# Stack rows six partitions apart with constant rows first, and the q bias ahead of the first projection, in an eight-core attention and state-space layer

**Profiler page.** One profiled execution on the slowest core, in us unless ns is written; L12 is line 12 of the kernel. 1 busy time (PEld: TensorE's weight loads), 2 busy tenths in 40 slices (PEclk: granted clock), 3 DMA queues, 4 the chain that ended last, 5 costly groups with the idle time before them and its releaser, 6 DMA issues.

```text
span 131.2 us, 1982 instructions; the slowest of 8 cores (128.1 to 131.2 us)
## 1 busy us (share of the span) xinstructions
PE 109.9 (84%) x696; PEld 79.9 (61%) x699; DVE 81.7 (62%) x186; ACT 52.6 (40%) x106; POOL 40.0 (30%) x57
## 2 busy tenths in 40 slices
PE   5749999990798879899789989778899999899840
PEld 2149999990286334445347555555777899799520
DVE  2197354720657998979678589226698348637762
ACT  4153437774006410867757845163713042020200
POOL 6058305100004400200001993000745754570220
PEclk9999999999757756999999999999999999999997
DMA  3993058999999991000000000000000000000102
GB/s 81 172 309 88 18 103 141 105 114 115 127 117 117 196 383 37 5 4 2 4 5 4 0 0 5 0 0 0 0 0 0 7 0 2 0 0 0 54 26 80
DMA packets 6905, 7.95 MB, mean 61 GB/s; under 512 B 1486, under 2 KB 4880, under 8 KB 6896
## 3 DMA queue, kind: packets, MB, share of 16 engines
q1 hardware_dynamic: 6688, 7.44, 31.5%
q0 software_dynamic: 208, 0.40, 2.8%
HBM read 4.03 MB, written 0.52 MB: 35 GB/s over the span
## 4 chain that ended last, share of the span: by engine, by line
PE 55%; DVE 15%; DMA 10%; issue 8%; ACT 5%; SPq 3%; POOLq 1%; POOL 1%; DVEq 0%; ACTq 0%
PE x_bank L391 7%; PE o_bank L480 6%; DMA k_stack<-minus_rows 6%; PE o_bank L373 6%; DVE row_max L940 6%; PE x_bank L373 5%; PE m_bank L447 5%; PE s_bank L467 4%; DMA x2t<-in_x2t 4%; PE m_bank L373 3%; PE o_bank L524 3%; PE m_bank L524 3%; PE s_bank L373 2%; SPq L302 2%; ACT probs L752 1%
## 5 line engine op out<-in xcount | busy, mean ns | idle before, releaser
L940 DVE TENSOR_REDUCE row_max<-m_bank 128x2 f32<-128x512 f32 x32 | 21.2, 688 | 11.5 <-PE m_bank L447 11.3
L752 ACT ACTIVATE probs<-s_bank 128x512 f32<-128x512 f32 x32 | 18.3, 597 | 16.5 <-PE s_bank L467 16.2
L447 PE MATMUL m_bank<-k_stack,q_stack 97*128 97x256 bf16 x64 | 15.1, 325 | 6.7 <-DMA k_stack<-minus_rows 3.8
L447 PEld LDWEIGHTS m_bank<-k_stack,q_stack 97*128 97x128 bf16 x64 | 5.0, 108 | 16.0 <-DVE row_max L940 9.4
L467 PE MATMUL s_bank<-q_stack,k_stack 100*128 100x256 bf16 x64 | 11.7, 273 | 0.9 <-ACT probs L752 0.7
L480 PE MATMUL o_bank<-probs,v_ones 128*32 128x256 f32 x128 | 8.6, 385 | 1.6 <-ACT probs L752 1.6
L1315 POOL TENSOR_TENSOR state_in<-far_in,mod_n 128x512 f32<-128x512 f32 (+1 forms) x4 | 4.6, 1166 | 12.0 <-DVE mod_n L1014 12.0
L467 PEld LDWEIGHTS s_bank<-q_stack,k_stack 100*128 100x128 bf16 x64 | 5.4, 99 | 4.6 <-ACT probs L752 2.9
L1324 POOL TENSOR_TENSOR qk_room<-qk_room 128x448 f32<-128x448 f32 (+2 forms) x6 | 5.9, 979 | 7.5 <-DVE qk_room L1043 7.3
L412 PE MATMUL o_bank<-warm 128*128 128x512 bf16 x15 | 5.7, 545 | 1.5 <-DVE warm L1103 1.4
L1294 POOL TENSOR_TENSOR far_in<-consts,sp 128x768 f32<-128x768 f32 x1 | 1.5, 1490 | 17.5 <-DVE sp L1147 17.5
(11 more groups left out here) (297 smaller groups left out, 288.8 us busy)
## 6 DMA issues: line engine op xcount, KB each, us to landing
q_stack<-qk_room SPq DMA_DIRECT2D x12, 128.0 KB, 6.3
k_stack<-qk_room SPq DMA_DIRECT2D x9, 128.0 KB, 9.7
x2t<-in_x2t SPq DMA_DIRECT2D x2, 256.0 KB, 5.6
xt<-in_xt SPq DMA_DIRECT2D x2, 256.0 KB, 6.1
wg<-in_wg SPq DMA_DIRECT2D x1, 512.0 KB
out<-result SPq DMA_DIRECT2D x2, 256.0 KB, 2.0
k_stack<-qk_room POOLq DMA_DIRECT2D x3, 128.0 KB, 5.8
soma_room<-in_wq SPq DMA_DIRECT2D x1, 256.0 KB, 3.0
```

The costliest lines, as they stand in the source:

```text
L447: last = mm(dst[:, T * t:T * t + T], q_stack[b][rows, slot(h), blk(t)], k_stack[b][rows, slot(h), :], start=True, stop=True)
L752: fn(probs[:, h % 8, :, :], halves(bank_of[f"a{h}", b]), ACT.Exp).then_inc(probs_ready.sem, 1)
L940: v.reduce_max(row_max[b][:, :, h], halves(bank_of[f"m{h}", b]), AX.X).then_inc(max_ready.sem, 1)
```

**Starting point.**

- time, median of 3 runs (lowest to highest): 132.72 us (132.07 to 133.11)
- span of the profiled execution, slowest core: 131.2 us
- spans of the 8 cores: 128.1 to 131.2 us
- busy PE, DVE, ACT, POOL: 109.9, 81.7, 52.6, 40.0 us
- chain that ended last, by engine: PE 55%, DVE 15%, DMA 10%, issue 8%
- in it: PE x_bank L391, DMA k_stack<-minus_rows: 7%, 6% of the span
- DMA to landing: q_stack<-qk_room, 128 KB each, x12: 6.3 us (median)
- DMA to landing: k_stack<-qk_room, 128 KB each, x9: 9.7 us (median)
- DMA rate, third slice of 40 (loads from HBM): 309 GB/s

**Task.**

```python
query = seq2 + b_self
key = jnp.concatenate([seq1 + b_prev, seq2 + b_self], 1)
q = (query @ Wq + bq)...          # 16 heads of 16
k = (key @ Wk + bk)...
score_prev = jnp.einsum('bhqd,bhkd->bhqk', q, k[:, :, :l1]) * SCALE
score_self = (q * k[:, :, l1:]).sum(-1, keepdims=True) * SCALE
score_prev = jnp.where(mask[:, None, None, :], score_prev, -jnp.inf)
weights = softmax(concatenate([score_prev, score_self], -1))
attn = weights[..., :-1] @ v[:, :, :l1] + weights[..., -1:] * v[:, :, l1:]
x = x + attn @ Wo + bo
...
# second layer: gates, causal averages with 16 time constants, a layer norm
x = x + layer2(x)
```

**Change tried.** The six copies of a stack lie interleaved instead of one behind the other: copy `at` takes the partitions `at`, `at + 6`, `at + 12` and so on, not `16 * at` to `16 * at + 15`. The constant rows of both items are issued ahead of all parts, once GpSimd has made the mask rows, which it now does behind the memsets of v_ones and the rest of wk. On TensorE the product for the q bias moves ahead of the first projection, with 7 fillers before it and 5 behind it (10 before), and the product for the k bias moves ahead of the first k projection. VectorE makes the rest of wq straight behind its cut, and adds the q bias before it takes up item 1.

```diff
--- before.py
+++ after.py
@@ -45,9 +45,9 @@
 
 DVE_BIAS, DVE_EXP, DVE_BLEND, DVE_NEAR, DVE_DONE = 6, 11, 16, 22, 24
 ACT_EXP = 7
-POOL_ROWS, POOL_VALUES, POOL_FAR = 4, 8, 11
-
-WARM = 10
+POOL_VALUES, POOL_ROWS, POOL_FAR = 6, 8, 11
+
+WARM, WARM_LATER = 7, 5
 
 FILLING = 6
 
@@ -299,7 +299,7 @@
                 wait(eng, ready[n], b, 1)
                 for at, pairs in enumerate(PARTS):
                     if pairs[side] == n:
-                        eng.dma_start(stack[b][DH * at:DH * at + DH, :, :], part[b][n]).then_inc(done[b], 16)
+                        eng.dma_start(stack[b][at:MASK_ROW:len(PARTS), :, :], part[b][n]).then_inc(done[b], 16)
 
         @block.sync
         def _(sp_eng):
@@ -327,8 +327,6 @@
 
             def other_rows(b):
 
-                if b == 0:
-                    sp_eng.wait_ge(set_pool, POOL_ROWS)
                 same_rows(q_stack[b], MASK_ROW, one_row[:, :], stack_consts)
                 same_rows(k_stack[b], TOP_ROW, minus_rows[:, :], stack_consts)
                 same_rows(k_stack[b], MASK_ROW, mask_rows[b:b + 1, :], mask_stacked[b])
@@ -339,10 +337,11 @@
                 dst = q_stack[b][TOP_ROW:TOP_ROW + NPARTS, :, :].rearrange("r (h e) t -> r h e t", e=NB)[:, :, e, :]
                 sp_eng.dma_start(dst, top_t[b][:, e, :]).then_inc(max_stacked[e][b], 16)
 
+            sp_eng.wait_ge(set_pool, POOL_ROWS)
             other_rows(0)
+            other_rows(1)
             stack_parts(sp_eng, 0, q_part, q_stack, (q_high, q_mid, q_low), q_stacked, 0)
             stack_parts(sp_eng, 0, k_part, k_stack, (k_high, k_mid, k_low), k_stacked, 1, (1, 2))
-            other_rows(1)
             stack_parts(sp_eng, 1, q_part, q_stack, (q_high, q_mid, q_low), q_stacked, 0)
             stack_parts(sp_eng, 1, k_part, k_stack, (k_high, k_mid, k_low), k_stacked, 1)
             for name, dst in loads_rest:
@@ -584,17 +583,19 @@
             pe.wait_ge(set_dve, 1)
             for _ in range(WARM):
                 keep_warm(o_bank[1])
+            pe.wait_ge(loaded_cols, 16)
+            pe.wait_ge(loaded_wq, 16)
+            bias_product("bias_q", wq, COLS["b_self"], 1)
+            for _ in range(WARM_LATER):
+                keep_warm(o_bank[1])
             pe.wait_ge(wq_copied, 1)
             pe.wait_ge(wq_rested, 1)
             q_of(0)
-            pe.wait_ge(loaded_cols, 16)
-            pe.wait_ge(loaded_wq, 16)
-            bias_product("bias_q", wq, COLS["b_self"], 1)
+            pe.wait_ge(loaded_wk, 16)
+            bias_product("bias_k", wk, COLS["b_self"], 2)
             pe.wait_ge(wk_copied, 1)
             pe.wait_ge(wk_rested, 1)
             k_of(0)
-            pe.wait_ge(loaded_wk, 16)
-            bias_product("bias_k", wk, COLS["b_self"], 2)
             q_of(1)
             k_of(1)
             split_product("ks", pe_ks, 0, wk_parts, x2_parts[0])
@@ -1105,15 +1106,18 @@
             step(v.scalar_tensor_tensor(sp_t[:, :], taus, -1.0, taus, ALU.mult, ALU.min))
             dve.wait_ge(loaded_wq, 16)
             cut(wq_bits[ALL], wq[ALL], wq_cut)
+            rest(wq_parts[1][ALL], wq[ALL], wq_bits[ALL], wq_cut, wq_rested)
             dve.wait_ge(x2_in[0], 16)
             cut(x2_bits[ALL], x2t[0][ALL], x2_cut[0])
-            rest(wq_parts[1][ALL], wq[ALL], wq_bits[ALL], wq_cut, wq_rested)
             rest(x2_parts[0][1][ALL], x2t[0][ALL], x2_bits[ALL], x2_cut[0], x2_rested[0])
             dve.wait_ge(loaded_wk, 16)
             cut(wk_bits[ALL], wk[ALL], wk_cut)
             dve.wait_ge(x_in[0], 16)
             cut(x_bits[ALL], xt[0][ALL], x_cut[0])
             rest(x_parts[0][1][ALL], xt[0][ALL], x_bits[ALL], x_cut[0], x_rested[0])
+            dve.wait_ge(set_pe, 1)
+            step(v.tensor_tensor(bias_q[:, :], bank_of["bias_q", 0][:, 0:2], cols[:, 0:2], ALU.add))
+            step(v.tensor_scalar(bias_q[:, :], bias_q[:, :], SCALE, None, ALU.mult))
             dve.wait_ge(x2_in[1], 16)
             dve.wait_ge(x2_copied[0], 1)
             cut(x2_bits[ALL], x2t[1][ALL], x2_cut[1])
@@ -1121,9 +1125,6 @@
             dve.wait_ge(x_in[1], 16)
             dve.wait_ge(x_copied[0], 1)
             cut(x_bits[ALL], xt[1][ALL], x_cut[1])
-            dve.wait_ge(set_pe, 1)
-            step(v.tensor_tensor(bias_q[:, :], bank_of["bias_q", 0][:, 0:2], cols[:, 0:2], ALU.add))
-            step(v.tensor_scalar(bias_q[:, :], bias_q[:, :], SCALE, None, ALU.mult))
             rest(x_parts[1][1][ALL], xt[1][ALL], x_bits[ALL], x_cut[1], x_rested[1])
             dve.wait_ge(loaded_wv, 16)
             cut(wv_bits[ALL], wv[ALL], wv_cut)
@@ -1271,20 +1272,20 @@
             load(lens_i[:, :], "lens", loaded_mask)
             step(g.memset(one_row[:, :], 1.0))
             step(g.memset(minus_rows[:, :], -1.0))
+            for b in range(B):
+                step(g.memset(v_ones[b][:, :, :, DH:32], 0.0))
+                step(g.memset(v_ones[b][:, :, :, DH:DH + 1], 1.0))
+            assert done[0] == POOL_VALUES
+
+            def rest(dst, whole, bits, after, done_):
+                pool.wait_ge(after, 1)
+                g.tensor_tensor(dst[:, :, :], whole[:, :, :], bits[:, :, :], ALU.subtract).then_inc(done_, 1)
+
+            rest(wk_parts[1], wk, wk_bits, wk_cut, wk_rested)
             pool.wait_ge(loaded_mask, 32)
             step(g.tensor_copy(lens[:, :], lens_i[:, :]))
             step(g.tensor_scalar(mask_rows[:, :], iota_k[:, :], lens[:, 0:1], MASKED, ALU.is_ge, ALU.mult))
             assert done[0] == POOL_ROWS
-
-            def rest(dst, whole, bits, after, done_):
-                pool.wait_ge(after, 1)
-                g.tensor_tensor(dst[:, :, :], whole[:, :, :], bits[:, :, :], ALU.subtract).then_inc(done_, 1)
-
-            rest(wk_parts[1], wk, wk_bits, wk_cut, wk_rested)
-            for b in range(B):
-                step(g.memset(v_ones[b][:, :, :, DH:32], 0.0))
-                step(g.memset(v_ones[b][:, :, :, DH:DH + 1], 1.0))
-            assert done[0] == POOL_VALUES
             rest(wv_parts[1], wv, wv_bits, wv_cut, wv_rested)
             stack_parts(pool, 0, k_part, k_stack, (k_high, k_mid, k_low), [k_high_stacked], 1, (0,))
             step(g.memset(minus_half[:, :], -0.5))
```

**Outcome.** The kernel now needs 5.0% less time.

The changed kernel takes 125.96 us (median; 125.37 to 126.40) against 132.52 us before: a ratio of 0.950, 95% interval 0.946 to 0.954, or 6.6 us less.

The account below looks back on a forecast made before the run. The prediction took the kernel, where the change acts, to be bound by the copies into the stacks. It summed 132.7 - 5.0 (earlier row maxima) - 1.0 (clock) = 126.7 us, range 123.5 to 130.3.

Parts of the forecast that it names:

- the rate at which the DMAs write the stacks: Copies into the stacks: 16 destination rows spread over 96 partitions should be written faster than 16 neighbours; loads reach 309 GB/s, copies 114.
- the constant rows, issued first, help by themselves only until the parts of item 0 have landed: Copy queue before the row maxima: moving constant rows forward helps only until item 0's parts, just ahead of them, have landed.
- the parts come some 3 us earlier: VectorE: with the k bias product ahead of the k projection, its 2.84 us wait goes and parts come some 3 us earlier.
- TensorE's own work then decides: Before the row maxima: TensorE's work, ending at about 29.7 us, ends 1 to 2 us earlier without its waits.
- The term of 5.0 us: Start of the first row maxima: from 33.46 us to 28.5 us, a gain of 5.0 us, mostly kept.
- the clock may stay up, worth another 1 us: After the row maxima start: without the idle stretch before it, the granted clock of 0.74 may stay up, worth 1 us.
- the first projection's start hardly moves: TensorE's first projection: its start at 8.43 us hardly moves, as the fillers end there.
- The way to a slower time: Stack copies: spread rows written no faster and the block of constants costing 1.1 us give 133.8 us; chance of slower 0.04.

**Why the prediction was right, and which of its steps missed.**

The prediction said 126.7 us (a gain of 5 us by an earlier start of the row maxima and 1 us by a higher clock) and 125.96 was measured, within its range.

**The main cause is the rate at which the DMAs write the stacks.** A copy of 128 KB goes to 16 rows. With these in 16 neighbouring partitions the DMA engines were full (a share near or above 1 in the profile) at 110 to 144 GB/s between 20.5 and 26 us, over all cores of the four kernels that have them so; with the rows six partitions apart the changed kernel's slowest core had 248 GB/s there. The rows of the kernel before and of the changed kernel, for that stretch (length, busy PE, PEld, DVE, ACT, POOL, granted clock, DMA share, GB/s):

```profile
20.50:26.00 5.50, 5.50 (x49) 5.50 (x47) 3.53 (x6) 3.83 (x8) 2.12 (x5) 1.00 1.05 140
...
20.50:26.00 5.50, 5.50 (x49) 5.50 (x48) 2.86 (x5) 3.83 (x8) 0.31 (x1) 1.00 0.87 248
```

The spread alone, in a kernel that is otherwise the one before, gained 5.3 us, as TensorE's wait before the row maxima fell from between 3.2 and 6.4 us to at most 0.64 us. The changed kernel with the spread alone taken back took 134.26 us, 8.3 us more. Rows two apart, over 32 partitions, gave 230 GB/s and 126.65 us. The Trainium skill, "SBUF — State Buffer", section "Door 1: The DMA port swizzle", says that DMA bandwidth goes by how many of 16 ports the partitions reach, and gives the map. By its map 16 neighbours put four rows on each of 4 ports; rows two apart reach 8 ports and rows six apart 13 or 14, with at most two rows on any port in both. From 4 to 8 ports the traces agree: 111 and 230 GB/s. From 8 to 13 or 14 the measured rate hardly follows the count of ports: 230 and 248 GB/s. That the port with the most rows sets the rate would fit all three, but was not tested, and which row uses which port no trace here shows.

**That the constant rows, issued first, help by themselves only until the parts of item 0 have landed: right.** Alone this change gained 0.8 us (131.55 us), and the wait went from the rows of -1 to a k part of item 0.

**That the parts come some 3 us earlier, and that this counts beside the spread: the readiness was right, its worth was not.** The last part of k of item 0 left VectorE at 23.11 us before and at 20.49 us after, 2.6 us earlier. But with the new order on TensorE, VectorE and GpSimd alone the kernel took 132.07 us against 132.39, the same within the noise: the copies started earlier, into a full queue, and the wait of TensorE on the slowest core grew from 3.80 to 6.79 us. The prediction set two causes side by side where one gates the other.

**That TensorE's own work then decides: right on the slowest core, but the term was too small.** The prediction had the row maxima start at 28.5 us, from a TensorE that is done 1 to 2 us earlier than 29.7 us. It was done at 26.99 us, 2.7 us earlier, and went on at once. The term of 5.0 us measured 6.6 us (33.46 to 26.83 us). On the profiled cores two things make up the 2.7 us. The chain before has two groups of eight small bias matmuls between the projections, 1.5 us each:

```profile
11.34 1.50 PE o_bank L373 x8
...
15.60 1.51 PE o_bank L373 x8
```

After the change only one is left there. And the projection matmuls followed each other at 0.21 us until 20.5 us before, but only until 16.0 us after, then at 0.12 us; some 13 fewer of the long distances make about 1.2 us, an estimate from these distances. The prediction spoke only of waits. Nor is TensorE the whole answer: on six of the eight cores it still waited 0.56 to 1.34 us before the row maxima.

The new order pays here: with the spread alone, the slowest core had its projections done only at 30.0 us. From 127.1 to 126.0 us is what constant rows and order add to the spread. The two intervals (0.951 to 0.967 and 0.946 to 0.954) overlap, and these two parts were not separated from each other; the wait for the rows of -1 with the spread alone, 0 to 0.6 us, bounds the first.

**That the clock may stay up, worth another 1 us: right in kind, 1.5 us measured.** From the start of the row maxima to the second scores the granted clock was

```profile
33.40:51.90 18.50, 16.18 (x69) 8.90 (x72) 14.89 (x30) 3.82 (x9) 2.98 (x2) 0.63 0.98 169
...
27.00:43.80 16.80, 13.34 (x71) 6.75 (x70) 14.75 (x30) 5.30 (x12) 2.99 (x2) 0.80 0.59 173
```

0.63 before and 0.80 after (of 2.4 GHz, so a mixture of the two levels, 1.2 and 2.4 GHz). VectorE has the same work in both, 14.89 and 14.75 us. The two lines of the chain for the projection of the values of item 1, before and after, show where the time is:

```profile
36.61 2.93 PE x_bank L391 x12
...
29.99 1.67 PE x_bank L390 x12
```

It took 2.93 us right behind the idle stretch and 1.67 us without one, 1.3 of the 1.5 us. The kernel with the spread alone bears out that the idle stretch before it is the reason, as it leaves TensorE's order as it was: the wait shrank to at most 0.64 us, and this projection took 1.66 to 1.68 us on all eight cores. In the kernel before it took 2.93 us on seven cores and 1.68 us on one, behind waits of 3.2 to 6.4 us. So the two go together with few exceptions; what makes the exceptions is not shown.

**That the first projection's start hardly moves: right.** On the profiled core it went from 8.43 to 8.65 us, as the five fillers end only then. Without them it started at 7.54 us on the slowest core, and the time was the same, 125.48 us.

**The way to a slower time was near, partly by luck.** The prediction said 133.8 us if the spread rows are written no faster and the constant rows, issued in one block ahead of the parts, cost their 1.1 us. The changed kernel with neighbouring rows took 134.26 us. There the block did cost: the same kernel with item 1's constant rows behind the parts took 132.07 us, 2.2 us less. Only about 0.5 us of that is a later start of the row maxima (mean of the cores 32.8 against 32.2 us), which is the path the prediction named. The rest was not foreseen, and its cause stays open; in the profiled execution the slowest core lost 1.8 us in the second scores, at a granted clock of 0.63.

**What to carry to other kernels.**

When a DMA queue is full, compare its rate with what the same engines reach elsewhere in the profile. Here it was 114 against 309 GB/s, and the choice of destination rows, one line, was worth 5.3 of 6.6 us. Work that is ready earlier (0.3 us, within the noise) and rows put first in the queue (0.8 us) were worth little while the queue drained slowly, and both together cost 1.9 us: measure what feeds a saturated resource only after its rate is settled.

**What the runs showed of the hardware.**

- Copies of 128 KB inside SBUF, in runs of 1 KB, ran at 111 GB/s into 16 neighbouring partitions and at 230 and 248 GB/s into 16 partitions two and six apart: all DMA traffic of the slowest core between 20.5 and 26 us, in three kernels that differ only in this. Over all eight cores it was 110 to 127, 213 to 243 and 233 to 249 GB/s.
- The cores of one launch reach TensorE's full pace at very different times. In the kernel before, the distance between projection matmuls of 256 columns fell from 0.21 to 0.12 us for good at 11.6 us on one core and at 20.7 us on the slowest. Others had the short distance for a few matmuls between 8 and 10 us and then the long one until 16.0 to 20.0 us. The record of the granted clock has 1.00 for the slowest core from 8 to 26 us, where the matmuls' distance changed.
- In the three kernels with the old order on the compute engines two cores of eight had the long distance beyond 20 us. In the five with the new order all had left it by 17.2 us, though seven of their forty cores fell back to it between 21 and 26 us, at a granted clock of 0.50 around 23 to 25 us. The late cores were the slowest ones of the kernel with the spread alone (first row maxima at 30.0 and 30.3 us, the others 26.0 to 28.7).
- The projection of the values of item 1, twelve matmuls behind the first row maxima, took 2.3 to 2.93 us on 29 of 32 cores where TensorE had waited 2.2 to 7.4 us (the four kernels with neighbouring rows), and 1.66 to 1.69 us on 29 of 32 cores where it had waited at most 1.97 us (the four with spread rows).
